# Reordering the last pair of linear attention on TensorE and VectorE

## What was changed

The transposes of `n[0]` go to bank 0 instead of bank 2 and wait for the query copy that last read bank 0. VectorE splits the first sequence before its first division. The bias matmuls write bank 1 instead of bank 6 and come, with the first up product, between the two sequences' products; the second up product and the first output come between the two attended transposes.

```diff
-        FIRST_NB = [2, 7]
+        FIRST_NB = [0, 7]
...
                 def ff_bias1():
                     dve.wait_ge(lnb_ps, layer + 1)
-                    dve.tensor_tensor(b1_all[:, :], bank(YB[0])[:, 0:J], w_f[:, 2 * FF + 2:2 * FF + 2 + J],
+                    dve.tensor_tensor(b1_all[:, :], bank(TB[1])[:, 0:J], w_f[:, 2 * FF + 2:2 * FF + 2 + J],
...
                 stp = steps(PAIRS - 1, "la_back")
-                for s in range(2):
-                    attended(PAIRS - 1, stp, s)
-                    ff_split(0, s, FIRST_NB[s])
+                ff_split(0, 0, FIRST_NB[0])
+                attended(PAIRS - 1, stp, 0)
                 ff_bias1()
+                attended(PAIRS - 1, stp, 1)
+                ff_split(0, 1, FIRST_NB[1])
...
                 pe.wait_ge(n_ready[0], k + 1)
-                pe.wait_ge(t_free[1], k)
+                pe.wait_ge(qT_ready[0], layer * PAIRS + PAIRS)
                 transposes(pe, FIRST_NB[0], lambda t: n[0][:, t, :]).then_inc(nT_ps[0], 1)
                 pe.wait_ge(n_ready[1], k + 1)
                 pe.wait_ge(cm_ready[1], layer * PAIRS + PAIRS)
                 transposes(pe, FIRST_NB[1], lambda t: n[1][:, t, :]).then_inc(nT_ps[1], 1)
-                for s in range(2):
-                    products(PAIRS - 1, s)
-                for s in range(2):
-                    pe.wait_ge(att_ready[s], layer * PAIRS + PAIRS)
-                    attended_transposes(s)
+                products(PAIRS - 1, 0)
                 pe.wait_ge(d_f, layer * 16 + 32)
-                pe.wait_ge(w1_split, layer + 2)
+                pe.wait_ge(qT_ready[1], layer * PAIRS + PAIRS)
                 for j in range(J):
-                    ins = pe.matmul(bank(YB[0])[:, j:j + 1], w_f[:, j * P:(j + 1) * P],
+                    ins = pe.matmul(bank(TB[1])[:, j:j + 1], w_f[:, j * P:(j + 1) * P],
                                     w_f[:, 2 * FF + 1:2 * FF + 2], start=True, stop=True)
                 ins.then_inc(lnb_ps, 1)
-                for s in range(2):
-                    ff_up(f, s)
-                    output(PAIRS - 1, s, TB[s])
+                pe.wait_ge(t_free[1], k)
+                pe.wait_ge(w1_split, layer + 2)
+                ff_up(f, 0)
+                products(PAIRS - 1, 1)
+                pe.wait_ge(att_ready[0], layer * PAIRS + PAIRS)
+                attended_transposes(0)
+                ff_up(f, 1)
+                output(PAIRS - 1, 0, TB[0])
+                pe.wait_ge(att_ready[1], layer * PAIRS + PAIRS)
+                attended_transposes(1)
+                output(PAIRS - 1, 1, TB[1])
```

## What the kernel has to compute

```python
for i in range(DEPTH):                      # 4 layers, width 128, 8 heads, buckets of 64
    h = layer_norm(x, ln1_g[i], ln1_b[i])
    q, k, v = (split(h @ wq[i]), split(h @ wk[i]), split(h @ wv[i]))
    att = causal_linear_attn(q, k, v)       # softmax(q), exp(k), running sums over buckets, a division
    x = x + (att @ wo[i] + bo[i])
    h = layer_norm(x, ln2_g[i], ln2_b[i])
    x = x + (gelu(h @ w1[i] + b1[i]) @ w2[i] + b2[i])
```

## Baseline

| what | before |
|---|---|
| time, median of 3 runs (us) | 1111.13 (1110.75 to 1113.32) |
| profiled execution: time, span (us) | 1112.17, 1110.3 |
| PE busy | 1042.2 us, 94% of the span |
| DVE, ACT, POOL busy | 70%, 67%, 61% |
| mean granted TensorE clock, whole span | 0.987 |
| lowest granted clock in a 2 us window of the fourth layer's stretch (625 to 641 us) | 0.50 |

### Its profile

The page is one execution under the profiler, slowest core; times in us unless marked ns, Lnnn a source line. Parts: engine busy times, 40 slices in busy tenths (PEclk is TensorE's granted clock), DMA queues, the critical chain, the costliest instruction groups (busy, mean ns, idle before and its releaser), DMA issues.

```text
span 1110.3 us, 19573 instructions
## 1 busy us (share of the span) xinstructions
PE 1042.2 (94%) x5416; PEld 756.1 (68%) x5416; DVE 776.9 (70%) x2288; ACT 743.8 (67%) x1345; POOL 682.6 (61%) x1000
## 2 busy tenths in 40 slices
PE   5999988799999999899999999799999999999998
PEld 3767655686668766786668766576766667676765
DVE  2576689775557754675557633688888888888886
ACT  2555647464566555664566555698888888898886
POOL 7733277876138652676238631586868777786956
PEclk9999999899999999999999999999999999999999
DMA  4200000001000010001000000000000000000000
GB/s 137 67 0 1 1 0 20 1 0 30 11 20 1 1 41 1 19 0 33 8 20 1 1 0 1 1 10 11 10 9 10 10 9 10 19 10 9 10 11 10
DMA packets 14030, 15.58 MB, mean 14 GB/s; under 512 B 5152, under 2 KB 10144, under 8 KB 13856
## 3 DMA queue, kind: packets, MB, share of 16 engines
q1 hardware_dynamic: 12960, 12.93, 4.0%
q0 software_dynamic: 1024, 2.10, 0.7%
HBM read 12.91 MB, written 2.11 MB: 14 GB/s over the span
## 4 chain that ended last, share of the span: by engine, by line
PE 41%; issue 18%; DVE 13%; ACT 13%; POOL 13%; POOLq 1%; DVEq 0%; DMA 0%; ACTq 0%
ACT pr L1300 6%; PE ps L1442 6%; PE ps L265 5%; PE ps L1673 5%; ACT ps L1299 4%; POOL cm L480 4%; DVE hT L1030 3%; PE ps L1497 3%; POOL rstd L342 2%; PE ps L1540 2%; PE ps L1412 2%; PE ps L1413 2%; PE ps L1414 2%; PE ps L1530 2%; PE ps L1514 2%
## 5 line engine op out<-in xcount | busy, mean ns | idle before, releaser
L1299 ACT ACTIVATE ps<-ps,c_moe 128x512 f32<-128x512 f32 x256 | 168.6, 659 | 44.6 <-DVE hT L1030 44.3
L1030 DVE TENSOR_TENSOR hT<-ps,rb 128x512 f32<-128x512 f32 x256 | 174.3, 681 | 13.3 <-PE ps L1638 12.5
L1300 ACT ACTIVATE pr<-hT,c_moe 128x512 f32<-128x512 f32 x256 | 183.5, 717 | 0.0
L1442 PE MATMUL ps<-g,w_f 128*128 128x512 f32 x320 | 164.2, 595 | 0.0
L1636 PE MATMUL ps<-x_hi,w_up_hi 128*128 (+1 forms) x256 | 148.1, 578 | 3.9 <-DVE kT L1049 2.3
L1175 ACT ACTIVATE g<-ps,b_all 128x512 f32<-128x512 f32 x128 | 86.8, 689 | 63.0 <-PE ps L1414 62.9
L340 POOL TENSOR_TENSOR st_nmean<-st_mv,minus_t 128x4 f32<-128x4 f32 x80 | 16.1, 201 | 176.1 <-DVE st_mv L647 176.1
L480 POOL TENSOR_TENSOR cm<-cm 128x136 f32<-128x136 f32 x192 | 90.8, 473 | 49.0 <-DVE cm L889 36.5
L836 DVE TENSOR_TENSOR x<-ps,x 128x512 f32 (+1 forms) x64 | 44.2, 690 | 99.1 <-PE ps L265 72.0
L1412 PE MATMUL ps<-x_hi,w_hi 128*128 128x512 f32 x160 | 103.0, 644 | 1.7 <-DVE x_lo L664 1.7
L1049 DVE TENSOR_TENSOR qT<-ps,pr 128x512 f32<-128x512 f32 x128 | 88.1, 688 | 20.1 <-ACT pr L1300 18.8
(11 more groups left out here) (159 smaller groups left out, 2580.4 us busy)
## 6 DMA issues: line engine op xcount, KB each, us to landing
w_f<-ffn_w SPq DMA_DIRECT2D x5, 515.5 KB, 3.4
w_up<-moe_up SPq DMA_DIRECT2D x4, 512.0 KB, 3.8
out<-h_tok SPq DMA_DIRECT2D x8, 256.0 KB, 2.3
rb<-ratio_rows SPq DMA_DIRECT2D x7, 256.0 KB, 4.8
w_la<-attn_w SPq DMA_DIRECT2D x4, 257.0 KB, 2.7
w_dn<-moe_dn SPq DMA_DIRECT2D x4, 256.0 KB, 4.1
w_down<-moe_down SPq DMA_DIRECT2D x1, 1024.0 KB, 9.5
x<-emb,idx POOLq DMA_INDIRECT x32, 2.5
```

The lines of the kernel that those rows point to most:

```text
L1030: dve.tensor_tensor(z2[u % 2][:, :], bank(MZB[u % 4]), rb[:, turn(b)], ALU.mult).then_inc(mz2_ready, 1)
L1299: act.activation(bank(MZB[u % 4]), bank(MZB[u % 4]), ACT.Gelu, bias=b1)
L1300: act.activation(g2[u % 2][:, :], z2[u % 2][:, :], ACT.Gelu, bias=b1).then_inc(mg_ready, 1)
L1442: ins = pe.matmul(bank(YB[s]), w_f[:, FF + j * P:FF + (j + 1) * P], g[u % 4][:, :], start=(j == 0), stop=(j == J - 1))
```

## Timing with the edit

Change in run time: -0.82%.

| what | after | before, same runs |
|---|---|---|
| time, median of 4 runs (us) | 1102.34 (1101.26 to 1103.52) | 1111.05 |
| ratio to before, 95% interval | 0.9918 [0.9906, 0.993] | |
| span of the profiled execution (us) | 1100.9 | 1110.3 |
| PE busy (us) | 1040.8 | 1042.2 |

The change makes the kernel 8.7 us faster. TensorE does the same work and is busy almost as long. In the four stretches that the change rearranges, idle time and time at the lower clock went. Over the whole execution the mean granted clock hardly moved (0.988 after, 0.987 before), since the clock also falls elsewhere. From the changed lines on, a line of code has a number one to five higher than before.

The account below looks back on a forecast made before the run. The prediction took TensorE's waits to set the stretch's end, then ScalarE's table load. Four layers gain 11.5 us without clock falls, about 5 with them; it took 9 us, giving 1102 us, range 1098 to 1108.

Parts of the forecast that it names:

- TensorE sets the end of the stretch, by waiting and then by work that was queued behind a late result: Last pair's stretch, each layer: TensorE waits 0.68 us for DVE's mark, then 1.44 us for the second sequence's attended values.
- The wait for VectorE's mark goes: Before the norm transposes: the 0.68 us wait goes, since bank 0 is free and they follow the last query transposes.
- The lower clock after the gap is a cost of its own: After the 1.44 us idle, in three of four layers: lost clock makes up about 1.7 us of the 3.3 us gain.
- That the shorter gaps end it: Stretches of four layers: if the clock no longer falls, they gain 3.3 us three times and 1.6 us once.
- The sum: Four layers together: 11.5 us gained if the clock no longer falls, about 5 us if it does; 9 us taken.
- The way from the second attended values to the first Gelu: Values at 256.9; transposes 0.65, ScalarE's copy 0.6 and table load 1.28 us lead to the first Gelu at about 260.1.
- The second products keep waiting for POOL's running sums: Second products of the attention: they wait until about 253.8, so the second attended values come about 0.3 us earlier.
- ScalarE's table load becomes the new limit: Before the first Gelu: the 1.28 us load, formerly hidden behind slow matmuls, becomes the new limit.
- The gain stays in the feed forward: Feed forward after the stretch: it runs without TensorE idle, so the gain should stay.

## Review

### Why the prediction was right

The forecast was 1102 us in a range of 1098 to 1108, and 1102.34 us was measured (ratio 0.9918), 8.7 us less than before. The stretch that the change touches runs, in each of four layers, from the last query transposes to the first down product of the feed forward. Point by point:

- **TensorE sets the end of the stretch, by waiting and then by work that was queued behind a late result: shown.** This is the main cause. Before, 5.3 us of TensorE work stood between the second attended values and the first down product (382.68 to 387.97 us in the second layer, whose clock stayed at 1.00): transposes, bias matmuls, three up products and two outputs. After, it takes 4.0 us (255.94 to 259.92), since by then the bias matmuls and two up products are done and the first output is under way. The stretch takes 11.08 us instead of 12.43 at the same clock: 1.35 us in each of four layers, 5.4 us. The forecast had 1.6 us a layer.
- **The wait for VectorE's mark goes: shown.** The norm transposes start 0.44 us after the last query transposes (248.84 to 249.28) instead of 1.28 (250.05 to 251.33). With only the old bank and its wait put back into the changed kernel, the stretch was 0.82 to 0.88 us longer, and the kernel took 1106.41 us instead of 1102.34.
- **The lower clock after the gap is a cost of its own: shown. That the shorter gaps end it: seen in the stretches, not over the whole execution.** In the kernel before, the granted clock fell to about 0.5 in the stretches of three layers, after TensorE's wait of 1.44 us. With only this gap filled by transposes that nobody reads, the clock stayed at 1.00 in all four stretches of the profiled execution, and those of the three layers that had lost it shrank by 1.6 us each, close to the forecast's 1.7. In timed runs that kernel gained 3.0 us (ratio 0.9972 [0.9962, 0.9982]), not the 4.9 us of three falls. The rest of the gain, 8.7 - 3.0 = 5.7 us, is close to the 5.4 us of the rearrangement at one clock. The forecast did not reckon with falls elsewhere. The changed kernel kept the clock in the stretches but lost it after the tower, at about 684 to 696 us, and the filled one at about 690 to 694. From the tower's last down product to the end they took 419.26 and 418.69 us; the kernel before, with no fall there, took 417.52. That is one execution of each: whether a kept clock in the stretches makes the later fall likelier is not shown.
- **The sum.** The forecast set 11.5 us if the clock no longer falls, 5 if it does, and took 9. The traces give 10.3 us over the four stretches, the timed runs 8.7 us. That the median lies within 0.4 us of the forecast is luck: a middle was taken between the two cases. In the stretches the clock did stay up, the case of the 11.5 us, and that sum would have missed by 2.8 us.
- **The way from the second attended values to the first Gelu: the length was right, its terms were not.** The forecast had the values at 256.9 us and added 0.65 for transposes, 0.6 for the copy and 1.28 for the table load. That makes 259.4, yet it put the first Gelu at 260.1, 0.7 us later, with no term for it. Measured, the Gelu starts 3.24 us after the values (255.94 to 259.18), where the forecast had 3.2. The 0.7 us is a wait that the forecast did not name: the values are ready at 255.94, and TensorE, still at the first output that was moved ahead, transposes them from 256.64.
- **"The second products keep waiting for POOL's running sums", so that the second attended values come 0.3 us earlier: wrong.** POOL's sums ended at 249.31 + 3.23 = 252.54 us, and the second products started at 253.16, when TensorE was through with the bias matmuls and the up product put ahead of them. They start 4.32 us after the last query transposes instead of 3.84 (253.89 - 250.05), 0.48 us later. VectorE gives that back, since no split stands between its two divisions any more, and the values come 7.10 us after the query transposes, against 7.15 before: 0.05 us earlier, not 0.3. With the bank and the early split but without the new order, TensorE did wait for POOL, 1.24 us, and its second attended transposes started 6.67 us after the query transposes.
- **ScalarE's table load becomes the new limit: shown.** The first down product waits 0.58 us for the first Gelu, and the chain runs from the copy of the second attended values through the 1.28 us load and the Gelu. The Trainium skill (ScalarE: Activation LUTs, section "What ACT_TABLE_LOAD costs") gives 1283 ns for the load, which this trace confirms, and a drain of about 1380 ns with each switch, which this trace does not show: the copy ends at 257.87, the load runs from 257.89 to 259.17, and the Gelu starts at 259.18.
- **The gain stays in the feed forward: shown between the layers.** From the first down product of the first layer to the last query transposes of the second it took 111.42 us before and 111.51 after. Behind the last layer 1.7 us were given back in the profiled execution, where the clock fell.

The two halves of the change bring more together than the sum of what each brings alone. At a clock of 1.00 the new order without the bank takes 0.5 us off a layer (11.90 against 12.43) and the bank without the new order 0.5 us (11.94); together they take 1.35. VectorE's early split is in both, so its own share is not separated. The order alone pulls work out from behind the second attended values but holds up the second products, and so those values; the bank alone brings them earlier but leaves 5.3 us of work behind them. In timed runs the order alone kept 4.2 us (1106.41 against 1110.65) and the bank with the split alone 3.6 us (1107.01); in each of these some of it is the clock.

What stays open is what makes the clock fall. In the old order TensorE waited 0.59 to 0.68, 0.36 to 0.43 and 1.44 us in every layer, and the clock fell in three of four. The second and the third layer had the same three waits (0.59, 0.43 and 1.44 us), and it fell in the third alone. With the 1.44 us filled it fell in none. With waits of 1.24 and 1.03 us, in the kernel with the bank and the split but the old order, it fell in one layer of four, though all four had these waits within 0.02 us. With one wait of 1.63 us after unbroken work, put into the changed kernel, it fell in none of the profiled execution, though other runs of that kernel were up to 6.8 us longer at a lower mean clock. So the waits of a stretch do not decide it by themselves, and no rule for it was settled.

### What to carry to other kernels

Look for the result that comes last in a stretch and ask what is queued behind it that does not need it: here 1.35 us per layer came from moving such work ahead, and the work moved may even delay the late result a little (0.48 us to the second products) and still win. Where several layers do the same work, compare their durations: the one layer whose clock did not fall gave the price of the fall (1.6 us) from the trace of the kernel before alone, and, beside the trace after, the price of the rearrangement (1.35 us). Do not book a lower clock seen in one profiled execution as a gain in every execution: price it from timed runs, where filling the gap brought 3.0 us and not 4.9, and look whether the clock falls somewhere else instead.

After the move, the next limit is ScalarE's table load behind the last copy. The Trainium skill (ScalarE: Activation LUTs, section "Table sets: the hidden batching unit") says that cheap functions such as a copy come with every set, by which the load could stand ahead of that copy, in the 1.69 us that ScalarE idles there; this was not tried.

### What the runs showed of the hardware that was not expected

TensorE doing useless work made the kernel faster: twelve transposes in an idle gap, 1.47 us of them in each layer, took 3.0 us off the time. An idle of 1.63 us, longer than the 1.44 us one that it fell after, left the granted clock at 1.00 in all four layers of one execution, and of two layers with the same waits one lost the clock and one did not. The mean granted clock did not tell the cost: 0.987 before and 0.988 after, with spans 9.4 us apart. And ten runs of one kernel, the changed one with that idle put in, spread over 6.8 us with mean granted clocks from 0.993 to 0.984, where ten runs with the gap filled spread over 2.4 us.
